# A gated cross-attention and mixture-of-experts kernel: the maximum of half of the heads is subtracted on VectorE in place of TensorE, with new instruction orders

## The chip, the cores and the metric

The kernel runs on one core of a Trainium2 chip. The metric is the device time of one execution in microseconds. The median of three runs of the kernel before is 568.79 us (568.62 to 569.88). The profile is of one further execution.

## What is computed

A batch of 128 sequences of 64 rows of width 128 (8192 rows in all) goes through one block. The reference, cut to what matters:

```python
qp, kp, vp = layernorm(x) @ Wq.T, ctx @ Wk.T, ctx @ Wv.T
kp, vp = rope(kp), rope(vp)                       # 16 heads of width 8
scores = einsum('bhqd,bhkd->bhqk', qh, kh) / sqrt(8)
weights = softmax(scores, axis=-1)                # over 64 keys
x = x + tanh(g_xattn) * (merge(weights @ vh) @ Wp.T + bp)

logits = layernorm(x) @ gate_kernel               # 8 experts, best 2 of them
w = softmax(top_k(logits, 2))
y = sum over the two experts of w * ((silu(z @ w0) * (z @ w1)) @ wo)
x = x + tanh(g_ffn) * y
```

## The kernel before

**Tiles and stages.** The rows are cut into 64 tiles of 128 (two sequences each). In the first stage, attention, every tile passes through all five engines; its two best experts are found, and its normalised rows are written by indirect DMA (GpSimd) to a list per expert in HBM (`lists`). In the second stage the lists are read in tiles of 256 rows (68 expert tiles), each goes through one expert's two layers, and an indirect DMA scatters the rows to `results`. At the end the two results of a row are fetched and added to `x1`.

**The order of the work** is written by hand. Every engine has a function `attention_step(s)`: a list of pieces of work in the order in which the engine's queue gets them, each for tile `s + offset` (`if t := ATT_PE.at(s, 3)` is tile s + 3). `Pipeline` unrolls 8 steps in a loop, with single steps before and after it. Engines meet only in semaphores: `wait_for(eng, sem, t)` waits until the semaphore has been raised for tile t; `back=2` waits for two tiles earlier, which guards a buffer or a PSUM bank.

**The softmax of a tile** goes in two halves of 8 heads (`h` = 0 and 1), each in a PSUM tensor `psH[h]` of two banks. In each bank columns 0 to 255 hold scores (rows are queries; 4 heads by 64 keys), columns 256 to 511 the turned probabilities. The steps:

- `scores` (TensorE, L468): 8 matmuls per half, keys masked by head (`kmask`, VectorE, L1004) against `qT`.
- `maxima` (VectorE, L959): maximum over the 64 keys, into `mx`.
- `shift` (TensorE, L474): a matmul of minus the identity with the broadcast `mx` adds the negated maxima onto the scores in PSUM, 2 per half.
- `exponentials` (ScalarE, L686): from PSUM into `ex`, with the layer norm's `rs` as scale.
- `turn` (TensorE, L482): four 128x128 transposes of `ex` into columns 256 to 511 of the same banks.
- `probabilities` (ScalarE, L690): copy of these to `pT` in SBUF. The next tile's scores of this half wait for it.
- PV (TensorE, L549): 16 products with `v9`, whose column of ones gives the denominators, into `psG`; VectorE takes the reciprocal (L997) and the product (L999) into `on`.

Then `on` is transposed (L496), copied (`oT`, L708), and multiplied with the output weights (L524) on top of the residual (L513) in `psO`. VectorE adds the bias: first the router's logits (L965), then the row `x1` (L966).

**Other pieces.** TensorE transposes the input rows of both x and context (L503, L504) and makes keys and values (L493) and queries (L488). VectorE multiplies by cosine and sine (L1029, L1039); GpSimd adds the two (`kvr`, L1211); TensorE turns the keys (L568); ScalarE copies the values (L741). For the layer norms VectorE gathers statistics (L980, L1009, L1015, L1023), GpSimd forms the reciprocal roots (L1198, L1200), and ScalarE normalises `x1` into `zp` (L680). Once in four tiles VectorE and GpSimd work out the routing: the experts' one-hot comparison `oh` (L969), `gap`, `chosen`, `place` (from a TensorE count of earlier rows, L452, L453), `hit` (L942), the weights (L949, L950) and the destinations (L955). The list scatters are L1162, the result scatters L1225. The first table of expert tiles (`first_table`, L848 on) is worked out in pieces, one a step, after tile 48.

PSUM has eight banks: `psH` two by two, `psX` (transposed inputs, turned keys), `psK` (keys and values), `psO` (queries, attention product), `psG` (transposed output, PV, places).

Of the kernel before, what the change touches and what calls it, by code (L numbers as in the profile page):

```python
# [7 lines left out]
F32R = mybir.dt.float32r  # L8
# [116 lines left out]
def flamingo_block(nc, A, out):  # L125
    with ExitStack() as ctx:
# [48 lines left out]
        mx = sb("mx", [P, H], F32R)  # L175
# [42 lines left out]
        shift_ps, exp_done = [sem(f"shift_ps{h}") for h in range(2)], [sem(f"exp_done{h}") for h in range(2)]  # L218
# [46 lines left out]
        psA, psB = [psH[0][:, 0, :], psH[0][:, 1, :]], [psH[1][:, 0, :], psH[1][:, 1, :]]  # L265
        psZ, psY = [psX, psK], [psO, psG]
# [63 lines left out]
        with nc.Block() as block:  # L330
# [114 lines left out]
            def _(pe):  # L445


                def places(t):
# [3 lines left out]
                    pe.matmul(psG[:, 384:384 + 4 * E], lower[:, :], chosen[:, :, :], start=True, stop=False)  # L452
                    pe.matmul(psG[:, 384:384 + 4 * E], allone[:, :], before[:, :, :], start=False, stop=True).then_inc(place_ps, 4)  # L453

                def count():
                    pe.matmul(psG[:, 0:E], allone[:, :], before[:, 0, :], start=True, stop=True).then_inc(count_ps, 1)

                def busy(n, into):

                    for _ in range(n):  # L460
                        pe.transpose(into, ident[:, :], ident[:, :])

                def attention_step(s):
                    def scores(t, h):
                        for b in range(2):
                            for g in (2 * h, 2 * h + 1):
                                r, c = slice(32 * g, 32 * g + 32), slice(b * S, (b + 1) * S)
                                last = pe.matmul(psH[h][c, g % 2, 0:256], qT[r, t.buf(2), c], kmask[r, t.buf(2), :, c],  # L468
                                                 start=True, stop=False, skip_group_check=True)
                        last.then_inc(s_ps[h], 1)  # L470

                    def shift(h):
                        for g in (2 * h, 2 * h + 1):
                            last = pe.matmul(psH[h][:, g % 2, 0:256], minus[:, :],  # L474
                                             mx[:, 4 * g:4 * g + 4].unsqueeze(2).broadcast_to([P, 4, S]),
                                             start=False, stop=True, skip_group_check=True)
                        last.then_inc(shift_ps[h], 1)
# [7 lines left out]
                    def queries(t):  # L485
                        wait_for(pe, xc_sb, t)
                        wait_for(pe, x1_done, t, back=3)
                        pe.matmul(psO[:, 0:P], wT[:, 0, :], xcT[:, t.buf(8), 0:P], start=True, stop=True).then_inc(q_ps, 1)  # L488

                    if t := ATT_PE.at(s, 4):  # L490
                        wait_for(pe, xc_sb, t)
                        wait_for(pe, rope_done, t, back=1)
                        pe.matmul(psK[:, 0:2 * D], xcT[:, t.buf(8), P:2 * P], wT[:, 1:3, :], start=True, stop=True).then_inc(kv_ps, 1)  # L493
                    if t := ATT_PE.at(s, 1):
                        wait_for(pe, on_done, t)
                        pe.transpose(psG[:, 0:P], on[:, t.buf(2), :], ident[:, :]).then_inc(oT_ps, 1)  # L496
                    if t := ATT_PE.at(s, 2):
                        wait_for(pe, exp_done[1], t)
                        turn(t, 1)
                    if t := ATT_PE.at(s, 5):  # L500
                        rows_in(pe, t)
                        wait_for(pe, k_sb, t, back=2)
                        pe.transpose(psX[:, 0:P], xring[:, t.buf(4), :], ident[:, :])  # L503
                        pe.transpose(psX[:, P:2 * P], cring[:, t.buf(4), :], ident[:, :]).then_inc(xc_ps, 1)  # L504
                    if t := ATT_PE.at(s, 2):
                        wait_for(pe, exp_done[0], t)
                        turn(t, 0)
                    if t := ATT_PE.at(s, 1):
                        if u := ATT_PE.at(s, 3):
                            wait_for(pe, q_sb, u)  # L510
                        if static(s, -1):
                            pe.wait_ge(logit_ready, 4)
                        pe.matmul(psO[:, 368:368 + XW], xcT[:, t.buf(8), 0:P], idg[:, :], start=True, stop=False, skip_group_check=True)  # L513
                    if (t := ATT_PE.at(s, -1)) and t.buf(4) == 3:
                        wait_for(pe, oT_sb, t, back=-2)
                        places(t)
                    if static(s, EARLY + 2):
                        pe.wait_ge(oT_sb, EARLY + 4)
                        pe.wait_ge(before_done, EARLY)
                        pe.wait_ge(place_done, EARLY)  # L520
                        count()
                    if t := ATT_PE.at(s, 1):
                        wait_for(pe, oT_sb, t)
                        pe.matmul(psO[:, 368:368 + XW], oT[:, t.buf(2), :], wTg[:, :], start=False, stop=True, skip_group_check=True).then_inc(attn_ps, 1)  # L524
                    if t := ATT_PE.at(s, 3):
                        if static(s, -3):
                            pe.wait_ge(wT_sb, 2)
                        wait_for(pe, k_sb, t)
                        wait_for(pe, q_sb, t)
                        wait_for(pe, p_sb[1], t, back=1)  # L530
                        scores(t, 1)
                    if t := ATT_PE.at(s, 3):
                        wait_for(pe, p_sb[0], t, back=1)
                        scores(t, 0)
                    if t := ATT_PE.at(s, 2):
                        wait_for(pe, v9_done, t)
                        wait_for(pe, p_sb[0], t)
                        wait_for(pe, p_sb[1], t)
                        wait_for(pe, oT_sb, t, back=1)
                        if static(s, -2):  # L540
                            pe.wait_ge(logit_ready, 4)
                        if (n := ATT_PE.at(s, -1)) and n.buf(4) == 3:
                            wait_for(pe, place_done, n)
                        if static(s, EARLY + 2):
                            pe.wait_ge(early_table, 1)
                        for n in range(PAIRS):
                            for b in range(2):
                                o = n % 4 * P + b * S
                                last = pe.matmul(psG[b * S:(b + 1) * S, P + n * VW:P + n * VW + VPAD], pT[:, t.buf(2), n // 4, o:o + S],  # L549
                                                 v9[:, t.buf(4), b, n * VW:n * VW + VPAD], start=True, stop=True)  # L550
                        last.then_inc(pv_ps, 1)
                    if t := ATT_PE.at(s, 3):
                        if static(s, -3):
                            busy(6, psO[:, 128:256])
                        wait_for(pe, mx_done[1], t)
                        shift(1)
                    if static(s, -4):
# [5 lines left out]
                        busy(3, psH[1][:, 1, 256:384])  # L563
                    if t := ATT_PE.at(s, 4):
                        wait_for(pe, kvr_done, t)
                        if u := ATT_PE.at(s, 5):
                            wait_for(pe, xc_sb, u)
                        pe.transpose(psX[:, 256:384], kvr[:, t.buf(2), 0:D], ident[:, :]).then_inc(kT_ps, 1)  # L568
                        if not static(s, -4):
                            queries(t)  # L570
                    if t := ATT_PE.at(s, 3):
                        wait_for(pe, mx_done[0], t)
                        shift(0)
# [37 lines left out]
                def experts_step(s):  # L611
# [5 lines left out]
                    if static(s, 2):  # L617
                        pe.wait_ge(y_sb, 2)
                        places(Tile(8, None, NT - 1))
                    if static(s, 6):  # L620
                        pe.wait_ge(y_sb, 6)
                        pe.wait_ge(before_done, NT)
                        count()
# [3 lines left out]
                attention_step((None, ATT_PE.first))  # L627
# [12 lines left out]
                pe.wait_ge(wT_sb, 1)  # L640
                attention_step((None, ATT_PE.first + 1))
# [3 lines left out]
                ATT_PE.run(pe, attention_step, since=ATT_PE.first + 2, until=NT - 4)  # L645

                for n in (q_sb, k_sb):
                    pe.wait_ge(n, NT)
                rows_turned((None, -2))
                rows_turned((None, -1))  # L650
                attention_step((None, NT - 3))
                for n in (exp_done[0], exp_done[1], p_sb[0], p_sb[1]):
                    pe.wait_ge(n, NT)
                first_products((None, -1))
                attention_step((None, NT - 2))
                rows_turned((None, 0))
# [3 lines left out]
                pe.wait_ge(early_table, EARLY_READY)  # L660
                for n in (x1_done, oT_sb):
# [613 lines left out]
```

## Time and profile before

| what | us |
|---|---|
| median of three runs | 568.79 |
| the profiled execution | 573.32 |
| its span, first to last instruction | 571.2 |
| TensorE matmuls, busy | 534.0 |
| VectorE, busy | 406.4 |
| ScalarE, busy | 426.4 |
| GpSimd, busy | 374.2 |

The mean granted clock of TensorE is 0.983 of full speed. Attention takes the time from about 12 to 345 us, the experts from about 341 us on. A row of an order of time has: start in us, length in us, engine, line, operation, output and inputs, the count of merged instructions, and in brackets the engine's idle time ahead of it with what ended it.

### The profile page before, as it was taken

The numbers are of one execution on the slowest core, as the hardware profiler recorded it, in microseconds if no ns is written. First come the engines' busy times: TensorE is split into PE (matmuls) and PEld (weight loads), VectorE is DVE, ScalarE is ACT, GpSimd is POOL, SyncE is SP. The second block draws the span as 40 slices with busy tenths as digits, with TensorE's granted clock in tenths as the row PEclk, the third lists the DMA queues.
The fourth block names the chain that finished last, engine by engine and source line by source line (L and its number), as shares of the span: only waits on it lengthen the run. The fifth ranks groups of instructions, "written<-read, shape, count | busy, mean of one in ns | idle before, by whom it ended". The sixth has DMA issues, their size and how long they took to land. (4 is left out here: it accounts for less than half of the span.)

```text
span 571.2 us, 20958 instructions
## 1 busy us (share of the span) xinstructions
PE 534.0 (93%) x6121; PEld 468.5 (82%) x6122; DVE 406.4 (71%) x1418; ACT 426.4 (75%) x1098; POOL 374.2 (66%) x516
## 2 busy tenths in 40 slices
PE   6999999999999999999999999998989999999850
PEld 5888888888888888888888878887879999998840
DVE  5789988989998998998999975474333333335653
ACT  3788898889888888888999886655556667777630
POOL 3224767677676776777776766777777776666560
PEclk9999999999999999999999999999999999999995
DMA  3721121111111111212112221324333333349977
GB/s 88 216 83 40 54 61 50 46 60 42 48 58 51 55 46 46 60 46 63 48 49 64 68 68 35 97 79 143 119 100 100 107 103 93 94 138 268 296 207 220
DMA packets 64242, 52.98 MB, mean 93 GB/s; under 512 B 8607, under 2 KB 60064, under 8 KB 64176
## 3 DMA queue, kind: packets, MB, share of 16 engines
q1 hardware_dynamic: 46848, 30.86, 19.2%
q0 software_dynamic: 8448, 16.93, 8.9%
q10 hardware_dynamic: 8880, 4.39, 2.6%
q8 instruction: 32, 0.52, 0.4%
q14 instruction: 34, 0.28, 0.2%
HBM read 29.44 MB, written 23.22 MB: 92 GB/s over the span
## 5 line engine op out<-in xcount | busy, mean ns | idle before, releaser
L1225 POOL DMA_INDIRECT results<-ys,zin x136 | 136.8, 1006 | 53.5 <-issue 40.9
L1162 POOL DMA_INDIRECT lists<-zp,dest x128 | 128.4, 1003 | 48.1 <-issue 39.8
L591 PE MATMUL psH<-zT,wcur 128*128 128x128 f32 (+1 forms) x760 | 130.9, 321 | 2.7 <-ACT wcur L749 2.7
L591 PEld LDWEIGHTS psH<-zT,wcur 128*128 128x128 f32 x760 | 109.5, 191 | 10.2 <-ACT wcur L749 3.7
L1066 DVE TENSOR_TENSOR hm<-psH,hs 128x512 f32<-128x512 f32 x68 | 47.0, 691 | 93.7 <-PE psH L591 50.2
L686 ACT ACTIVATE ex<-psH,rs 128x512 f32<-128x512 f32 x128 | 81.3, 685 | 30.1 <-PE psH L474 29.9
L959 DVE TENSOR_REDUCE mx<-psH 128x8 fp32r<-128x512 f32 x128 | 81.7, 679 | 6.1 <-PE psH L468 6.1
L549 PEld LDWEIGHTS psG<-v,pT 128*64 128x64 f32 x2048 | 64.9, 138 | 24.7 <-issue 24.7
L690 ACT COPY pT<-psH 128x512 f32<-128x512 f32 x128 | 75.1, 588 | 3.9
L482 PE MATMUL psH<-ident,ex 128*128 128x128 f32 x512 | 76.9, 273 | 0.3 <-ACT ex L686 0.3
L749 ACT COPY wcur<-w 128x512 f32 x95 | 56.0, 617 | 25.1 <-issue 15.7
L549 PE MATMUL psG<-v,pT 128*64 128x64 f32 x2048 | 73.7, 225 | 0.3 <-ACT pT L690 0.3
L1211 POOL TENSOR_TENSOR kvr<-ropA,ropB 128x256 f32<-128x256 f32 x64 | 46.5, 727 | 30.4 <-DVE ropB L1039 29.2
L741 ACT COPY v<-kvr 64x64 f32<-64x64 f32 x256 | 63.3, 247 | 2.2
L482 PEld LDWEIGHTS psH<-ident,ex 128*128 128x128 f32 x512 | 59.3, 140 | 6.3 <-ACT ex L686 1.4
L474 PE MATMUL psH<-mx,minus 128*128 128x256 f32 x256 | 61.5, 323 | 1.9 <-DVE mx L959 1.8
L468 PE MATMUL psH<-kmask,qT 32*64 32x256 f32 x1024 | 58.5, 403 | 0.1
L756 ACT ACTIVATE hs<-psH 128x512 f32<-128x512 f32 x68 | 40.3, 592 | 6.5 <-PE psH L591 6.2
L474 PEld LDWEIGHTS psH<-mx,minus 128*128 128x128 f32 x256 | 38.6, 190 | 7.2 <-DVE mx L959 3.6
L1004 DVE TENSOR_TENSOR kmask<-psX,hmask 128x512 f32<-128x512 f32 x64 | 43.8, 685 | 0.7 <-PE psX L568 0.7
L680 ACT ACTIVATE zp<-x,nmr,rs 128x256 f32 (+1 forms) x64 | 38.5, 601 | 3.4 <-DMA lists<-zp,dest 1.5
L493 PE MATMUL psK<-wT,xcT 128*128 128x256 f32 x128 | 38.7, 384 | 0.6 <-issue 0.2
(166 smaller groups left out, 977.1 us busy)
## 6 DMA issues: line engine op xcount, KB each, us to landing
yy<-results SPq DMA_DIRECT2D x16, 512.0 KB, 4.8
zin<-lists SPq DMA_DIRECT2D x41, 130.0 KB
out_dram<-x ACTq DMA_DIRECT2D x16, 256.0 KB
xring<-in_x_dram SPq DMA_DIRECT2D x31, 128.0 KB
cring<-in_ctx_dram SPq DMA_DIRECT2D x31, 128.0 KB
zin<-lists SPq DMA_DIRECT2D x54, 65.0 KB
results<-ys,zin POOLq DMA_INDIRECT x136, 2.5
w<-in_L_ffn_w_kernel_dram SPq DMA_DIRECT2D x2, 1024.0 KB, 7.4
```

The costliest lines, as they stand in the source:

```text
L468: last = pe.matmul(psH[h][c, g % 2, 0:256], qT[r, t.buf(2), c], kmask[r, t.buf(2), :, c], start=True, stop=False, skip_group_check=True)
L474: last = pe.matmul(psH[h][:, g % 2, 0:256], minus[:, :], mx[:, 4 * g:4 * g + 4].unsqueeze(2).broadcast_to([P, 4, S]), start=False, stop=Tr ...
L482: last = pe.transpose(psH[h][:, n // 2, o:o + P], ex[:, t.buf(2), h, n * P:(n + 1) * P], ident[:, :])
L549: last = pe.matmul(psG[b * S:(b + 1) * S, P + n * VW:P + n * VW + VPAD], pT[:, t.buf(2), n // 4, o:o + S], v9[:, t.buf(4), b, n * VW:n * V ...
L591: last = pe.matmul(bank[t.buf(2)][:, k * ET + c.start:k * ET + c.stop], wcur[:, t.buf(2), h, a, k * P:(k + 1) * P], zT[:, t.buf(2), c], st ...
L686: nc.scalar.activation(ex[:, t.buf(2), h, :].rearrange("p (g c) -> p g c", g=2), psH[h][:, :, 0:256], ACT.Exp, scale=rs[:, t.buf(4) // 2, ...
L690: nc.scalar.copy(pT[:, t.buf(2), h, :].rearrange("p (g c) -> p g c", g=2), psH[h][:, :, 256:512]).then_inc(p_sb[h], 1)
L741: last = nc.scalar.copy(dst, src)
L749: last = nc.scalar.copy(wcur[:, t.buf(2), h, :, :], w01[:, bass.ds(n, 1), :, :].squeeze(1))
L959: nc.vector.tensor_reduce(mx[:, 8 * h:8 * h + 8].rearrange("p (g n) -> p g n", g=2), psH[h][:, :, 0:256].rearrange("p g (n k) -> p g n k", ...
L1162: nc.gpsimd.indirect_dma_start(lists, bass.IndirectOffsetOnAxis(ap=dest[:, t.buf(4), j:j + 1], axis=0), zp[:, t.buf(4), j, :], None).then_ ...
L1225: nc.gpsimd.indirect_dma_start(results, bass.IndirectOffsetOnAxis(ap=zin[:, t.buf(8), h, D:D + 1].bitcast(U32), axis=0), ys[:, t.buf(8), h ...
```

## The change

**The second half's maximum is subtracted by VectorE.** `shift` on TensorE remains for half 0 alone. For half 1, VectorE's `maxima` writes to `mxd`, and a new VectorE `tensor_tensor` takes the scores from `psH[1]`, subtracts the broadcast maxima and writes `sd` in SBUF; ScalarE's exponential of half 1 reads `sd`. The semaphore `shifted` takes the place of `shift_ps[1]`; the next tile's scores of half 1 wait for it, no longer for the probability copy.

**PSUM is dealt out anew.** Half 1's turned probabilities get `psG` to themselves. PV moves beside keys and values in `psK`, the transposed output to `psO`, the places and the count to `psX` (in the experts' stage `psO`). In the experts' stage the same banks are dealt out in another order.

**The order of every `attention_step` is new**, and so are some offsets: keys, values and rope are made one tile further ahead, the attention product comes a step later, the maxima are the last of VectorE's step, GpSimd's scatters come one step earlier and both together, its rope addition is first. Some pieces of the start and of the hand-over to the experts are moved (expert products go into TensorE's step NT - 3).

The core of the diff:

```diff
-ATT_PE = Pipeline(NT, behind=1, ahead=5, unroll=8, steady=5, turns=5)
-ATT_DVE = Pipeline(NT, behind=2, ahead=6, unroll=8, steady=7, turns=5)
-ATT_ACT = Pipeline(NT, behind=7, ahead=1, unroll=8, steady=12, turns=5)
-ATT_POOL = Pipeline(NT, behind=6, ahead=5, unroll=8, steady=11, turns=5)
+ATT_PE = Pipeline(NT, behind=2, ahead=5, unroll=8, steady=6, turns=5)
+ATT_DVE = Pipeline(NT, behind=2, ahead=5, unroll=8, steady=7, turns=5)
+ATT_ACT = Pipeline(NT, behind=6, ahead=1, unroll=8, steady=11, turns=5)
+ATT_POOL = Pipeline(NT, behind=5, ahead=5, unroll=8, steady=10, turns=5)
...
-        mx = sb("mx", [P, H], F32R)
+        mx = sb("mx", [P, 8], F32R)
+        mxd = sb("mxd", [P, 8])
+        sd = sb("sd", [P, HALF])
...
-        psA, psB = [psH[0][:, 0, :], psH[0][:, 1, :]], [psH[1][:, 0, :], psH[1][:, 1, :]]
-        psZ, psY = [psX, psK], [psO, psG]
+        psA, psB = [psH[1][:, 0, :], psH[0][:, 0, :]], [psH[1][:, 1, :], psH[0][:, 1, :]]
+        psZ, psY = [psX, psG], [psK, psO]
...
-                    def shift(h):
-                        for g in (2 * h, 2 * h + 1):
-                            last = pe.matmul(psH[h][:, g % 2, 0:256], minus[:, :],
+                    def shift():
+                        for g in range(2):
+                            last = pe.matmul(psH[0][:, g, 0:256], minus[:, :],
                                              mx[:, 4 * g:4 * g + 4].unsqueeze(2).broadcast_to([P, 4, S]),
                                              start=False, stop=True, skip_group_check=True)
...
                             o = 256 + n % 2 * P
-                            last = pe.transpose(psH[h][:, n // 2, o:o + P], ex[:, t.buf(2), h, n * P:(n + 1) * P], ident[:, :])
+                            into = psG[:, n * P:(n + 1) * P] if h else psH[0][:, n // 2, o:o + P]
+                            last = pe.transpose(into, ex[:, t.buf(2), h, n * P:(n + 1) * P], ident[:, :])
...
+                    if t := ATT_DVE.at(s, 2):
+                        wait_for(dve, mx_done[1], t)
+                        wait_for(dve, exp_done[1], t, back=1)
+                        nc.vector.tensor_tensor(sd[:, :].rearrange("p (g n k) -> p g n k", g=2, k=S),
+                                                psH[1][:, :, 0:256].rearrange("p g (n k) -> p g n k", k=S),
+                                                mxd[:, :].rearrange("p (g n) -> p g n", g=2).unsqueeze(3).broadcast_to([P, 2, 4, S]),
+                                                ALU.subtract).then_inc(shifted, 1)
...
-                        nc.scalar.activation(ex[:, t.buf(2), h, :].rearrange("p (g c) -> p g c", g=2), psH[h][:, :, 0:256],
+                        nc.scalar.activation(ex[:, t.buf(2), h, :].rearrange("p (g c) -> p g c", g=2),
+                                             sd[:, :].rearrange("p (g c) -> p g c", g=2) if h else psH[0][:, :, 0:256],
                                              ACT.Exp, scale=rs[:, t.buf(4) // 2, t.buf(2):t.buf(2) + 1]).then_inc(exp_done[h], 1)
```

The new orders, by offset from the step (before the colon), in place of the diff's long hunks. "Per 4" is done for one tile in four.

```
TensorE  5: inputs turned | 2: shift of half 0 | 0: residual, attention product (wait q_sb, oT_sb)
         3: keys turned (waits for xc_sb of tile 5) | 5: keys and values (waits on_done, 4 back)
         1: output turned (waits x1_done, 1 back) | 2: turn of half 0 | -2: places, per 4 | 2: turn of half 1
         4: queries (wait oT_sb, 3 back) | 3: scores 1 (wait shifted, 1 back) | 3: scores 0 | 2: PV (waits rope_done of tile 5)
VectorE  1: reciprocal, on | 2: subtraction into sd | 4: aggregate, every other | -1: oh, per 4 | 0: logits, x1
         5: input statistics, every other | 3: kmask | 0: statistics, top | 5: sine product | 0: aggregate
         0: gap, per 4 | -2: place, per 4 | first table | 5: cosine product | -2: hit, weights, per 4
         -1: means, every other | -2: destinations, per 4 | 0: index | 0: idf, per 4 | -1: chosen, per 4 | 3: maxima 1 | 3: maxima 0
ScalarE  1: xcT | -2: exponentials 0, then 1 | -3: oT | -6: half gaps, per 4 | -2: probabilities 0, then 1
         0: qT | -1: values | -6: normalised
GpSimd   4: rope addition | -2: token numbers, per 4 | 0, 3: reciprocal roots | -2: count, per 4 | -5: both scatters
         -1: running counts and gaps, per 4
```

In the old orders, quoted below with the kernel's functions or above in words, the same offsets were: VectorE's maxima 2 and rope 4; TensorE's keys and values 4, output transpose and attention product 1, places -1; GpSimd's scatters -6; ScalarE's normalising -7.

## Rows read from the trace of the kernel before

**Rows 1.** Table of stretches, core 0: stretch, length, busy time of each engine, clock.
```profile
180.00:200.00 20.00, 19.80 (x290) 16.70 (x288) 18.33 (x75) 17.48 (x50) 13.79 (x22) 1.00 0.17 53
440.00:500.00 60.00, 60.00 (x474) 58.14 (x473) 22.05 (x42) 42.19 (x96) 43.22 (x45) 1.00 0.35 100
```

**Rows 2.** Order of time, TensorE, an attention step and a later row.
```profile
184.00 0.49 PE L474 MATMUL psH<-mx,minus 128*128 128x256 f32 x2
184.33 0.27 PE L568 MATMUL psX<-ident,kvr 128*128 128x128 f32 x1
184.44 0.39 PE L488 MATMUL psO<-xcT,wT 128*128 128x128 f32 x2
...
184.88 0.60 PE L493 MATMUL psK<-wT,xcT 128*128 128x256 f32 x2
185.32 0.27 PE L496 MATMUL psG<-ident,on 128*128 128x128 f32 x1
185.43 0.60 PE L482 MATMUL psH<-ident,ex 128*128 128x128 f32 x4
...
186.08 0.60 PE L482 MATMUL psH<-ident,ex 128*128 128x128 f32 x4
186.52 0.40 PE L513 MATMUL psO<-idg,xcT 128*128 128x136 f32 x2
186.75 0.40 PE L524 MATMUL psO<-wTg,oT 128*128 128x136 f32 x2
187.08 0.94 PE L468 MATMUL psH<-kmask,qT 32*64 32x256 f32 x16
187.95 1.15 PE L549 MATMUL psG<-v,pT 128*64 128x64 f32 x32
189.29 0.49 PE L474 MATMUL psH<-mx,minus 128*128 128x256 f32 x2 [0.20 <-DVE mx L959]
...
197.45 0.94 PE L468 MATMUL psH<-kmask,qT 32*64 32x256 f32 x16
```

**Rows 3.** Order of time, VectorE, the same stretch.
```profile
179.61 0.69 DVE L1004 TENSOR_TENSOR kmask<-psX,hmask 128x512 f32<-128x512 f32 x1
...
187.19 0.17 DVE L965 TENSOR_TENSOR logit<-psO,bpg 128x8 f32<-128x8 f32 x1 [0.47 <-PE psO L524]
187.30 0.29 DVE L966 TENSOR_TENSOR x<-psO,bpg 128x128 f32 x1
187.51 0.81 DVE L969 TENSOR_TENSOR oh<-iot,idf 128x64 f32<-128x64 f32 x1
...
188.56 1.28 DVE L959 TENSOR_REDUCE mx<-psH 128x8 fp32r<-128x512 f32 x2
...
198.18 1.29 DVE L959 TENSOR_REDUCE mx<-psH 128x8 fp32r<-128x512 f32 x2 [0.21 <-PE psH L468]
...
200.03 0.69 DVE L1004 TENSOR_TENSOR kmask<-psX,hmask 128x512 f32<-128x512 f32 x1
```

**Rows 4.** Groups by line, VectorE; the L969 row is the line's own view (min/median/max).
```profile
L959 DVE TENSOR_REDUCE mx<-psH 128x8 fp32r<-128x512 f32 x128 | 81.7, 679 | 6.1 <-PE psH L468 6.1
L1004 DVE TENSOR_TENSOR kmask<-psX,hmask 128x512 f32<-128x512 f32 x64 | 43.8, 685 | 0.7 <-PE psX L568 0.7
L863 DVE TENSOR_TENSOR early_past<-early_end,tile_no 128x328 f32<-128x328 f32 x1 | 0.5, 494 | 0.0
...
L969 DVE TENSOR_TENSOR oh<-iot,idf x16: 214/775/816, 43.7 to 346.2; 128x64 f32<-128x64 f32 x16
```

**Rows 5.** Order of time, GpSimd, the same stretch.
```profile
186.48 1.04 POOL L1200 TENSOR_TENSOR rs<-ve,mhalf 128x4 f32<-128x4 f32 x1
187.52 0.72 POOL L1211 TENSOR_TENSOR kvr<-ropA,ropB 128x256 f32<-128x256 f32 x1
```

**Rows 6.** Order of time at the hand-over, ScalarE and GpSimd.
```profile
347.46 0.63 ACT L763 ACTIVATE ys<-psO,zin 128x128 f32<-128x128 f32 x2 [1.16 <-PE psO L607]
355.44 1.00 POOL L1225 DMA_INDIRECT results<-ys,zin  x1 [0.30 <-issue]
```

More of the change, by code:

```diff
@@ L451, in places, with count @@
                     wait_for(pe, place_done, t, back=4)
[L452 to L456, printed above, removed]
+                    pe.matmul(into[:, 384:384 + 4 * E], lower[:, :], chosen[:, :, :], start=True, stop=False)
+                    pe.matmul(into[:, 384:384 + 4 * E], allone[:, :], before[:, :, :], start=False, stop=True).then_inc(place_ps, 4)
+                def count(into):
+                    pe.matmul(into[:, 416:416 + E], allone[:, :], before[:, 0, :], start=True, stop=True).then_inc(count_ps, 1)
                 def busy(n, into):
@@ L461, in busy, with inputs_turned, keys_values, queries @@
                         pe.transpose(into, ident[:, :], ident[:, :])
+                def inputs_turned(t):
+                    rows_in(pe, t)
+                    wait_for(pe, k_sb, t, back=3)
+                    pe.transpose(psX[:, 0:P], xring[:, t.buf(4), :], ident[:, :])
+                    pe.transpose(psX[:, P:2 * P], cring[:, t.buf(4), :], ident[:, :]).then_inc(xc_ps, 1)
+                def keys_values(t):
+                    wait_for(pe, xc_sb, t)
+                    wait_for(pe, rope_done, t, back=1)
+                    wait_for(pe, on_done, t, back=4)
+                    pe.matmul(psK[:, 0:2 * D], xcT[:, t.buf(8), P:2 * P], wT[:, 1:3, :], start=True, stop=True).then_inc(kv_ps, 1)
+                def queries(t):
+                    wait_for(pe, xc_sb, t)
+                    wait_for(pe, oT_sb, t, back=3)
+                    pe.matmul(psO[:, 0:P], wT[:, 0, :], xcT[:, t.buf(8), 0:P], start=True, stop=True).then_inc(q_ps, 1)
                 def attention_step(s):
@@ L500, in attention_step @@
[L500 to L508, printed above, removed]
+                    if t := ATT_PE.at(s, 5):
+                        if (n := ATT_PE.at(s, -3)) and n.buf(4) == 3:
+                            wait_for(pe, place_done, n)
+                        if static(s, EARLY + 4):
+                            pe.wait_ge(early_table, 1)
+                        inputs_turned(t)
@@ L526, in attention_step @@
                         if static(s, -3):
[L527 to L556, printed above, removed]
+                            busy(3, psH[1][:, 1, 256:384])
+                        if u := ATT_PE.at(s, 5):
+                            wait_for(pe, xc_sb, u)
+                        wait_for(pe, kvr_done, t)
+                        pe.transpose(psX[:, 256:384], kvr[:, t.buf(2), 0:D], ident[:, :]).then_inc(kT_ps, 1)
                     if static(s, -4):
@@ new lines, in attention_step @@
+                    if t := ATT_PE.at(s, 2):
+                        wait_for(pe, exp_done[1], t)
+                        wait_for(pe, p_sb[1], t, back=1)
+                        turn(t, 1)
+                    if (t := ATT_PE.at(s, 4)) and not static(s, -4):
+                        queries(t)
+                    if t := ATT_PE.at(s, 3):
+                        if static(s, -3):
+                            pe.wait_ge(wT_sb, 2)
+                        wait_for(pe, k_sb, t)
+                        wait_for(pe, q_sb, t)
+                        wait_for(pe, shifted, t, back=1)
+                        scores(t, 1)
@@ new lines, in attention_step @@
+                    if t := ATT_PE.at(s, 3):
+                        wait_for(pe, p_sb[0], t, back=1)
+                        scores(t, 0)
+                    if static(s, NT - 3):
+                        pe.wait_ge(place_done, NT - 4)
+                        rows_turned((None, -2))
+                        first_products((None, -1))
+                    if t := ATT_PE.at(s, 2):
+                        wait_for(pe, v9_done, t)
+                        if u := ATT_PE.at(s, 5):
+                            wait_for(pe, rope_done, u)
+                        wait_for(pe, p_sb[0], t)
+                        wait_for(pe, p_sb[1], t)
+                        for n in range(PAIRS):
+                            for b in range(2):
+                                o = n % 4 * P + b * S
+                                last = pe.matmul(psK[b * S:(b + 1) * S, 2 * D + n * VW:2 * D + n * VW + VPAD], pT[:, t.buf(2), n // 4, o:o + S],
+                                                 v9[:, t.buf(4), b, n * VW:n * VW + VPAD], start=True, stop=True)
+                        last.then_inc(pv_ps, 1)
@@ L1102, in _ @@
                 experts_step((None, 2))
-                rows(Tile(8, None, NT - 1))
+                rows(Tile(8, None, NT - 1), psO)
                 experts_step((None, 3))
```

351 lines of the change are left out of this document (174 added, 177 removed).

## The prediction

> **What bounds the kernel now.** I read the table of stretches first, then the order of time of TensorE, VectorE and GpSimd over one stretch, the groups by line, and last the hand-over to the experts. Between 180 and 200 us TensorE is busy for 19.80 of 20 us, VectorE for 18.33, ScalarE for 17.48; between 440 and 500 us, in the experts, TensorE for all 60 [rows 1]. The granted clock is 1.00, the upper of its two levels, in both.
>
> One attention step of TensorE runs without a gap: from the first subtraction (184.00) to the next step's (189.29) the starts follow one another, and only the last shows a wait of 0.20 for VectorE's maximum [rows 2]. Without that wait it is about 5.0 us. Four steps of VectorE, from one key masking to the fourth after, last 200.03 - 179.61 = 20.42 us, 5.105 a step [rows 3]. The 0.3 us over four clean steps is one event: the one-hot comparison L969 took 0.81 us [rows 3], though its shortest took 0.214 and its median 0.775 [rows 4], and the maxima that TensorE waits for come behind it. It started at 187.51, when GpSimd's addition of the rope halves ran from 187.52 for 0.72 us [rows 5]. So TensorE is the bound, and VectorE sits right below it: in an ordinary step it waits only ahead of the logits, 0.47 us [rows 3].
>
> **What TensorE loses.** The pair of subtractions for the second half goes. From its start to the next start is 184.33 - 184.00 = 0.33 us [rows 2], so TensorE's step falls to 5.0 - 0.33 = 4.7 us. Were VectorE free, 58 full steps would give back 58 x 0.4 = 23 us. It isn't.
>
> **What VectorE gains.** One subtraction of 128x512 from PSUM with a broadcast operand in SBUF. The nearest row is the key masking of the same form and size, 685 ns [rows 4]; as the next instruction starts some 0.08 us before such a one ends (187.30 + 0.29, next 187.51 [rows 3]), it takes 0.61 us of the queue. Lower end 0.58, upper end 0.69 (no overlap). Four steps of VectorE: busy now 18.33/20 x 20.42 = 18.7 us. Off goes 0.08 for each of some six waits, behind which an instruction can't overlap its forerunner: 0.5; off goes 0.6 for L969 if it meets no GpSimd addition; on come 4 x 0.61 = 2.44. That is 20.0 us, with 19.8 to 20.3 for the bounds: 5.0 a step, and no wait left in it. This replaces TensorE's 5.0 as the floor, so the 0.33 is nearly all spent.
>
> **Whether VectorE can run without waits.** The scores of the first half still go round through TensorE. From the start of the scores to the maxima 198.18 - 197.45 = 0.73 us [rows 2, 3]; two maxima 1.28 [rows 3]; 0.05 to the subtraction (188.56 + 0.68 for the first maximum, then 189.29) [rows 2 to 4]. Then the new order of TensorE: subtraction 0.33, attention product 187.08 - 186.52 = 0.56, key transpose 0.11, keys and values 0.44, output transpose 0.11, two turns of 0.44 each, queries two passes of 0.11 [rows 2]. Sum 4.71 us, under 5.0. The output transpose has a new wait, for the residual row `x1` of the tile before: VectorE starts the logits 0.44 us behind the product and ends x1 0.40 later [rows 2, 3], just when TensorE comes there; in steps where an aggregation or the comparison stands ahead of the logits it is 0.1 to 0.15 late, with both turns and the scores queued behind it. So the round is 4.7 to 4.85. The routing work (nine instructions in four tiles, some 1.0 us at 0.11 each) and the input statistics fall unevenly on the four steps: of VectorE's 20.0 they get about 5.2, 5.1, 5.0 and 4.8 (an estimate), and the later of queue and round gives 5.2 + 5.1 + 5.0 + 4.85 = 20.15. PV now comes behind both score halves, and its 1.15 us [rows 2] end about when VectorE wants the denominators: 0 to 0.14 a step. I take 20.25, against 20.42: -0.17 in four steps, over 14.5 such groups **-2.5 us**.
>
> **The rest of the edit.** The second half's scores now wait for the VectorE subtraction of the tile before, done early in the step, where they waited for its probability copy; the turned probabilities have psG to themselves, PV goes beside the keys in psK, the output transpose to psO, places to psX, and each gets a wait for its bank's reader. By the round above all are met before TensorE arrives; uncovered, each would hold the scores by its lateness. The exponential of the second half reads SBUF. No row shows that price; ScalarE is idle for 2.5 of 20 us [rows 1], so up to 0.6 us a step is hidden, and behind it stand the two probability copies. ScalarE's new order costs nothing on the same cover; beyond it the first to be late would be the transposed input, on which the keys' transpose now waits. The attention product one step later lengthens the drain by some 3 us, which expert products pulled ahead fill. On GpSimd, the rope addition goes first and both scatters, one step sooner, last; the software DMAs are the same number, and the reciprocal roots move ahead of them. SP's list is untouched, and its loads still wait for x1. The experts' banks are renamed only: TensorE stays full there [rows 1], nothing.
>
> The first routing table is some twelve VectorE instructions in a handful of steps; four are about half a microsecond as L863 [rows 4], the others 0.2: 2.5 to 3.4 us, hitherto inside VectorE's waits. Half of it comes out now: **+1 us** (0 to 3).
>
> At the hand-over GpSimd still issues list scatters until its first result scatter at 355.44, though the first results were written from 347.46 for 0.63 [rows 6]: 7 us of backlog. It is mostly the last four tiles' eight scatters, behind their destinations, and that stays; one step less depth saves part: **-1 us** (0 to -5).
>
> **Sum.** -2.5 + 1 - 1 = -2.5 on the profiled execution's 573.32 (span 571.2 plus 2.1 around it): 570.8. The median of the runs shown, 568.79, stands 4.5 lower, so I forecast **566.3 us**, with a range of its own of 563 to 570.
>
> **A rule to weigh.** What the rows show is the pair of L969 and L1211, above. The Trainium skill, SBUF — State Buffer, Who interferes with whom, says that a VectorE instruction with two SBUF inputs and a GpSimd instruction that reads SBUF exclude each other for a whole instruction, and that one SBUF input at most escapes. The trace agrees: 0.81 beside the addition, 0.214 at best. By it the new subtraction, one operand in PSUM, is safe at 0.61, and the orders decide the four others.
>
> **Rivals.**
> *A, slower: the lock moves.* In the new orders another comparison of two SBUF operands (the hits, the chosen experts, or the negated means) falls beside GpSimd's addition (0.72) or its power (1.04) [rows 5]. VectorE is saturated, so each meeting costs in full. For: hits are issued right where GpSimd's power comes free; two meetings in four steps cost 0.6 to 1.2. Against: the 0.6 of L969 may go at the same time. It decides from 0.2 us in four steps on, where my gain is used up. At 0.6: 14.5 x 0.6 = 8.7, so 575. The skill's rule of the paragraph above is this mechanism.
> *B, slower: the round is the bound.* If waits for x1, the transposed input or PV add 0.25 to the step throughout, four steps last 21.2: 14.5 x 0.8 = +11.6 against before, so 580. Against it are the 0.15 to 0.3 us of slack in my sums.
> *C, faster: VectorE keeps its bare sum.* 19.9 in four steps: -0.52 x 14.5 = -7.5, so 561.
> *D, faster: GpSimd's backlog goes.* Result scatters start as soon as results are there, 4 to 5 us earlier, and the experts' loads behind them: 562.
> *E, no change:* TensorE's 0.33 only becomes waiting, four steps stay at 20.4: 569.
>
> **How the numbers follow.** About 0.2%, 1.1 us, is what a measurement of this kernel can tell from no change. My forecast 0.40, of it 0.27 faster, 0.06 the same, 0.07 slower; A 0.20, of which 0.03 ends within the same; B 0.10; C 0.14; D 0.09; E 0.07, 0.04 of it the same and 0.03 slower. Faster 0.27 + 0.14 + 0.09 = 0.50; same 0.06 + 0.03 + 0.04 = 0.13; slower 0.07 + 0.17 + 0.10 + 0.03 = 0.37. The range takes in C and D at one end, A at the other, and leaves out the ends of B and the depths of C: 559 to 578.
>
> **What would show it.** In the trace after: TensorE's attention step with a gap of 0.3 to 0.4 us, VectorE busy 9.7 tenths or more; the new subtraction at 0.68 to 0.70 us; four key maskings 20.0 to 20.5 apart; the comparison L969's successor near 0.21. Comparisons of 0.6 us and more elsewhere would be A, VectorE idle ahead of the maxima or the logits B. The first result scatter less than 5 us behind the first results would be D. I am wrong if the four steps differ by over 0.6 from 20.25, or if the experts' stage, not the attention, carries the difference.

## The result and the profile after

The kernel after takes **580.23 us** (median of 10 runs, 576.92 to 582.12) where the kernel before takes 568.51 in the same comparison: a ratio of 1.0197, 95% interval 1.0166 to 1.0228. The forecast was 566.3 with a range of 559 to 578; it was wrong in sign, and the time lies above the range. One of the four executions of run 5 below, 592.02 us, fell into a slower state, and the numbers of that run leave it out.

The profiled execution of after has a span of 579.7 us. First the table of stretches, to set beside [rows 1], columns as there:

```profile
180.00:200.00 20.00, 17.43 (x221) 13.47 (x219) 15.62 (x64) 14.96 (x39) 12.62 (x18) 0.91 0.16 48
200.00:220.00 20.00, 19.70 (x284) 15.37 (x282) 19.61 (x80) 18.71 (x50) 13.28 (x21) 1.00 0.16 50
```

Two neighbouring stretches of the same work differ by 2.3 us of TensorE and 4 us of VectorE, and the clock with them. The second one is what the prediction described: VectorE full, TensorE nearly so. The first holds something else. VectorE's order of time shows it; beside [rows 3] read the key maskings and what stands between them:

```profile
140.92 0.68 DVE L1019 TENSOR_TENSOR kmask<-psX,hmask 128x512 f32<-128x512 f32 x1
...
146.22 0.26 DVE L989 RECIPROCAL rden<-psK 128x16 f32<-128x16 f32 x1 [2.15 <-issue]
...
184.81 0.68 DVE L1019 TENSOR_TENSOR kmask<-psX,hmask 128x512 f32<-128x512 f32 x1
...
190.40 0.26 DVE L989 RECIPROCAL rden<-psK 128x16 f32<-128x16 f32 x1 [2.44 <-issue]
190.69 0.29 DVE L991 TENSOR_TENSOR on<-psK,rden 128x128 f32<-128x128 f32 x1
190.90 0.68 DVE L996 TENSOR_TENSOR sd<-psH,mxd 128x512 f32<-128x512 f32 x1
...
229.02 0.68 DVE L1019 TENSOR_TENSOR kmask<-psX,hmask 128x512 f32<-128x512 f32 x1
...
234.55 0.26 DVE L989 RECIPROCAL rden<-psK 128x16 f32<-128x16 f32 x1 [2.39 <-issue]
```

Once in eight steps VectorE does nothing for 2.15 to 2.48 us ahead of the reciprocal of the denominators, and the releaser is "issue": it waits for no semaphore that the profile shows. The reciprocal is the first instruction of VectorE's step, and every eighth one is the first behind the back edge of its loop (the jump from the end of the loop's body to its start). With five turns the loop has four back edges. Eight steps last 184.81 - 140.92 = 43.89 and 229.02 - 184.81 = 44.21 us. Behind the pause TensorE shows long matmuls (its order of time, beside [rows 2]):

```profile
191.13 0.67 PE L475 MATMUL psK<-wT,xcT 128*128 128x256 f32 x2 [2.05 <-DVE on L991]
192.13 0.44 PE L542 MATMUL psO<-ident,on 128*128 128x128 f32 x1 [0.33 <-DVE x L1013]
192.37 1.06 PE L502 MATMUL psH<-ident,ex 128*128 128x128 f32 x4
193.22 1.06 PE L502 MATMUL psG<-ident,ex 128*128 128x128 f32 x4
...
198.92 0.60 PE L502 MATMUL psH<-ident,ex 128*128 128x128 f32 x4
```

Four transposes take 1.06 us in place of 0.60. The table of stretches has the granted clock there: still the upper level (1.00, 2.4 GHz) during the pause, in which TensorE was busy for 1.08 of 2.40 us, then 0.73 on the mean. The lower level (1.2 GHz) stands alone from 192.40 to 194.40 (0.50), when TensorE is busy throughout again.

```profile
188.00:190.40 2.40, 1.08 (x9) 0.82 (x7) 0.00 (x0) 1.24 (x3) 1.19 (x2) 1.00 0.10 31
190.40:196.80 6.40, 5.34 (x62) 4.01 (x62) 4.52 (x19) 3.81 (x10) 2.61 (x4) 0.73 0.15 44
192.40:194.40 2.00, 2.00 (x11) 2.00 (x9) 1.53 (x10) 0.94 (x3) 0.72 (x2) 0.50 0.00 0
```

The page's list of DMA queues says what "issue" may be. The queue of instruction packets, of after and then of before (packets, MB, share):

```profile
q14 instruction: 53, 0.43, 0.3%
```

```profile
q14 instruction: 34, 0.28, 0.2%
```

A packet is 0.43 MB / 53 = 8 KB. Between 110 and 260 us, where every engine goes round in its loop, before has no such packet and after has 16. One of these lies inside the pause shown above (the queue's line for 187.9 to 190.4 us):

```profile
q14 instruction: 1, 0.01, 1.2%
```

The queue does not say for which engine a packet is; the experiments do.

The groups of VectorE, by tile or line (columns: minimum, median, maximum in ns, then first and last start), beside [rows 4]:

```profile
L996 DVE TENSOR_TENSOR sd<-psH,mxd x64: 678/680/681, 16.0 to 348.5; 128x512 f32<-128x512 f32 x64
L1008 DVE TENSOR_TENSOR oh<-iot,idf x16: 207/216/439, 46.3 to 362.2; 128x64 f32<-128x64 f32 x16
L964 DVE TENSOR_TENSOR hit<-oh,place x16: 211/214/225, 53.4 to 371.0; 128x64 f32<-128x64 f32 x16
L1019 DVE TENSOR_TENSOR kmask<-psX,hmask x64: 661/676/692, 12.2 to 344.6; 128x512 f32<-128x512 f32 x64
```

The new subtraction costs what was forecast, and the one-hot comparison's 775 ns median has become 216 with no other comparison in its place. The last row gives the length of the attention: 344.6 - 12.2 = 332.4 us, where before it was 333.3 - 11.3 = 322.0:

```profile
L1004 DVE TENSOR_TENSOR kmask<-psX,hmask x64: 673/681/693, 11.3 to 333.3; 128x512 f32<-128x512 f32 x64
```

So the loss is in the attention, and the four back edges of the loop hold it.

### The profile page after: what moved, and what is told of

Same layout as the page of the kernel before. It is cut to its first block, busy times and chain, and to the rows that moved or that the text cites. A ratio compares the mean times of both kernels' runs of the same rounds, so it can differ in the third digit from the quotient of the medians.

```text
span 579.7 us, 20945 instructions
## 1 busy us (share of the span) xinstructions
PE 531.7 (92%) x5995; PEld 444.4 (77%) x5996; DVE 424.8 (73%) x1482; ACT 436.1 (75%) x1098; POOL 373.7 (64%) x516
## 4 chain that ended last, share of the span: by engine, by line
PE 61%; issue 13%; DVE 10%; DMA 5%; POOL 4%; ACT 2%; SPq 2%; ACTq 1%; DVEq 1%; POOLq 1%
PE psH L604 14%; PE psK L584 8%; PE psH L487 5%; PE psH L502 4%; PE psG L502 4%; PE psK L620 4%; PE psK L475 3%; PE psO L620 3%; POOL results L1253 3%; PE psH L493 3%; PE psO L542 3%; DVE mx L981 2%; PE psX L468 2%; PE psO L480 2%; DVE sd L996 2%
## 5 line engine op out<-in xcount | busy, mean ns | idle before, releaser
L584 PEld LDWEIGHTS psK<-v,pT 128*64 128x64 f32 x2048 | 65.1, 138 | 26.7 <-issue 26.7
L584 PE MATMUL psK<-v,pT 128*64 128x64 f32 x2048 | 73.8, 225 | 1.1 <-DVE ropA L1050 1.1
L695 ACT ACTIVATE ex<-sd,rs 128x512 f32<-128x512 f32 x64 | 45.7, 713 | 8.3 <-DVE sd L996 8.3
L981 DVE TENSOR_REDUCE mxd<-psH 128x8 f32<-128x512 f32 x64 | 44.2, 691 | 9.5 <-PE psH L487 9.1
L487 PE MATMUL psH<-kmask,qT 32*64 32x256 f32 x1024 | 48.3, 414 | 0.0
L695 ACT ACTIVATE ex<-psH,rs 128x512 f32<-128x512 f32 x64 | 44.0, 687 | 4.6 <-PE psH L493 2.5
L703 ACT COPY pT<-psH 128x512 f32<-128x512 f32 x64 | 37.5, 586 | 10.3 <-PE psH L502 9.1
L981 DVE TENSOR_REDUCE mx<-psH 128x8 fp32r<-128x512 f32 x64 | 43.5, 680 | 0.0
L996 DVE TENSOR_TENSOR sd<-psH,mxd 128x512 f32<-128x512 f32 x64 | 43.5, 680 | 0.0
L502 PE MATMUL psG<-ident,ex 128*128 128x128 f32 x256 | 41.0, 285 | 0.0
```

The lines of the kernel that those rows point to most:

```text
L502: last = pe.transpose(into, ex[:, t.buf(2), h, n * P:(n + 1) * P], ident[:, :])
L584: last = pe.matmul(psK[b * S:(b + 1) * S, 2 * D + n * VW:2 * D + n * VW + VPAD], pT[:, t.buf(2), n // 4, o:o + S], v9[:, t.buf(4), b, n * ...
L695: nc.scalar.activation(ex[:, t.buf(2), h, :].rearrange("p (g c) -> p g c", g=2), sd[:, :].rearrange("p (g c) -> p g c", g=2) if h else psH ...
L981: nc.vector.tensor_reduce((mxd if h else mx)[:, :].rearrange("p (g n) -> p g n", g=2), psH[h][:, :, 0:256].rearrange("p g (n k) -> p g n k ...
L996: nc.vector.tensor_tensor(sd[:, :].rearrange("p (g n k) -> p g n k", g=2, k=S), psH[1][:, :, 0:256].rearrange("p g (n k) -> p g n k", k=S) ...
```

## Experiments

The theory: the instructions of VectorE's loop do not all stay loaded, and are fetched again at each back edge. Its rivals: a back edge costs this much in any case; or the new waits and banks run dry once in eight steps. In VectorE's program, the loop of eight steps begins at instruction 257 in before and is 270 long; in after it begins at 279 and is 291 long. These are counts of VectorE's instructions in the program as built, waits and register operations included; two plain waits that follow one another become one instruction.

**1. Half the body.** VectorE's loop of after, unrolled by 4 in place of 8:

```diff
-ATT_DVE = Pipeline(NT, behind=2, ahead=5, unroll=8, steady=7, turns=5)
+ATT_DVE = Pipeline(NT, behind=2, ahead=5, unroll=4, steady=7, turns=10)
```

> The kernel after with VectorE's loop of attention steps unrolled by 4 instead of 8 (10 turns instead of 5); no instruction of a step changes. Theory 1, code: VectorE's loop of eight steps has become too long to stay loaded and is fetched again at each back edge, which is the idle time of 2.15 to 2.48 us ahead of the reciprocal once in 44 us and the rise of instruction packets from 34 to 53. Then half the body stays loaded: packets back to about 34, no idle time over 1 us ahead of the reciprocal, four steps 20.0 us throughout, and 564 to 566 us in place of 580. Theory 2, the back edge itself costs the time whatever the body: 10 back edges instead of 5, so 590 or more. Theory 3, the new bank for the turned probabilities and the waits of the new orders fall behind once in eight steps: nothing changes, 578 to 582.

Measured: **565.03 us**, ratio to before 0.9919 (0.9889 to 0.9949), 32 packets, and the reciprocal's only idle time is one wait of 3.2 us for PV, at the end of the attention (341.1 us). Key masking, by tile:

```profile
L1019 DVE TENSOR_TENSOR kmask<-psX,hmask x64: 653/675/691, 13.9 to 330.5; 128x512 f32<-128x512 f32 x64
```

With twice as many back edges the attention is 332.4 - (330.5 - 13.9) = 15.8 us shorter. This excludes a price of the back edge itself as the cause, and also the new waits and banks, which are the same in this kernel.

**2. Before with a longer body.** In each of the loop's steps, ahead of the logits:

```diff
+                    if s[0] is not None:
+                        for n, v in 2 * ((tables_in, 16), (turns_in, 32), (first_in, 32)):
+                            dve.wait_ge(n, v)
```

> The kernel before with extra waits on long-met semaphores ahead of VectorE's logits in the eight steps of its loop, 25 instructions more in a body of 270 (after has 291); no work is added, and an ordinary step waits there for 0.47 us anyway. Theory 1, code, by size: the loop is fetched again at each of four back edges, about 3.6 to 4.2 us each as in after, so 14 to 17 us more than before: 582 to 586, with about 53 instruction packets. Theories 2 and 3: the waits hide in the idle time, at most 0.1 us a step in 40 steps, so 568 to 572, with 34 packets.

Measured: 568.95 us, ratio 1.0002 (0.9981 to 1.0023), 34 packets. The theory failed in this form: a loop of 295 instructions costs nothing here, where one of 291 did in after. Length alone does not decide.

**3. Before with half the body** (unroll=4, turns=10).

> The kernel before with VectorE's loop unrolled by 4 (10 turns). It is the control of the first run. Theory 1: the loop of before stays loaded already, so nothing to gain: 568 to 570. Theory 2, back edges cost the time: five more of them, 3.6 us or more each where the step has no slack: 575 to 585. A gain of over 2 us would say that a part of the gain of the first run has nothing to do with the change.

Measured: 569.54 us, ratio 0.9998 (0.9975 to 1.0022). There is nothing to gain in before, so the gain of run 1 belongs to the change.

**4. The loop begun two steps later.**

```diff
-ATT_DVE = Pipeline(NT, behind=2, ahead=5, unroll=8, steady=7, turns=5)
+ATT_DVE = Pipeline(NT, behind=2, ahead=5, unroll=8, steady=9, turns=5)
```

> The kernel after with VectorE's loop begun two steps later (steady 9 instead of 7): the body keeps its 291 instructions and stands 64 instructions further on in the program. A packet of instructions is 8 KB, 128 instructions. Theory 1a, code, by size: the body is too long wherever it stands: 578 to 582, 53 packets. Theory 1b, code, by position: the body lies over one block of 128 more than the old one, and moving it by half a block ends that: 564 to 566, about 34 packets. Theory 3: 578 to 582 with four stalls at the same tiles rather than two steps later.

Measured: **565.76 us**, ratio 0.9934 (0.9908 to 0.996), 33 packets. The body is as long as in after; only its place differs (343 for 279). This is what theory 1b said. Three key maskings, each eight steps behind the last, the row of all of them, and the table of stretches:

```profile
123.02 0.68 DVE L1019 TENSOR_TENSOR kmask<-psX,hmask 128x512 f32<-128x512 f32 x1
...
163.02 0.68 DVE L1019 TENSOR_TENSOR kmask<-psX,hmask 128x512 f32<-128x512 f32 x1
...
203.02 0.68 DVE L1019 TENSOR_TENSOR kmask<-psX,hmask 128x512 f32<-128x512 f32 x1
```

```profile
L1019 DVE TENSOR_TENSOR kmask<-psX,hmask x64: 659/677/690, 12.4 to 329.9; 128x512 f32<-128x512 f32 x64
```

```profile
160.00:180.00 20.00, 19.71 (x298) 15.37 (x282) 19.68 (x80) 18.75 (x51) 14.79 (x23) 1.00 0.17 53
```

From 123.02 to 203.02 are sixteen steps, 80.00 us, 20.0 for four.

**5. The loop of before, moved.** Waits that are long met, ahead of VectorE's first statistics:

```diff
+                for _ in range(22):
+                    for n, v in ((zero_ready, 3), (wq_in, 16), (ident_ready, 2), (route_ready, 5)):
+                        dve.wait_ge(n, v)
```

> The kernel before with 44 instructions (waits that are long met) ahead of the attention on VectorE, whose loop so begins at instruction 301 of its program instead of 257; nothing in the loop changes, and VectorE waits at that place in the start for 1.75 us anyway. Worked out from the runs so far: of the loops begun at 257 (270 and 295 long), 279 (291 long) and 343 (291 long) only the one at 279 is fetched again, so a loop stays loaded if it touches two blocks and not if it touches three, and the first boundary lies some 26 to 64 instructions behind 279 less a block. Theory 1b, code, by position: 301 with 270 puts the loop before over one boundary more, and before shows the stalls of after: four back edges of 3.6 to 4.2 us, 583 to 588, about 53 instruction packets and idle time near 2.4 us ahead of the first instruction of VectorE's loop. Rival, something of the new orders is needed for the stall: 568 to 571, about 34 packets.

Measured: **586.20 us** (median of three; 583.15 and 588.65 are the others), ratio 1.0273 (1.0221 to 1.0325), 55 packets. The kernel before loses 17.5 us by the medians, 15.5 by the ratio, with not one instruction of its loop changed. VectorE's waits by line (us in total, times, longest), and one of the four places, now ahead of the logits, the first instruction in before's loop:

```profile
DVE logit L968 <- issue: 11.2, 4, 2.9
```

```profile
196.44 0.17 DVE L968 TENSOR_TENSOR logit<-psO,bpg 128x8 f32<-128x8 f32 x1 [2.91 <-issue]
```

Nothing of the new orders is needed for the pause. No engine's loop begins at another step than in before, so the pause is no meeting of several engines' back edges either. One piece of the expectation's working does not come out: from the runs up to then the boundary lies 17 to 34 instructions behind 279, not 26 to 64, and only most of these places foretell the pause at 301.

**6. TensorE kept busy in the pause.** Ahead of the keys and values in the step behind the back edge:

```diff
+                    if s[0] is not None and s[1] == 1:
+                        busy(18, psG[:, 0:P])
```

> The kernel after with 18 transposes of the identity on TensorE, about 2.0 us, in the one step of its loop in which it waits for VectorE's stalled product; their result is overwritten unread. Theory 1, first half of each loss the fetch (2.4 us of VectorE idle), second half TensorE's granted clock, which falls to 0.82 and 0.83 behind the wait, so that its four transposes take 1.06 instead of 0.60 us: with TensorE kept busy the clock stays at 1.00, each of the four losses falls from about 3.9 to 2.4, and the run takes 573 to 576. Rival, the second half is the refilling of the pipeline, or another fetch, and not the clock: transposes at 0.60, but 578 to 582. Rival, the clock falls all the same, or the transposes come on top: 580 to 588.

Measured: 576.37 us, ratio 1.0111 (1.0069 to 1.0154), 580.23 - 576.37 = 3.9 us less than after and just above the 573 to 576 of theory 1. TensorE's order of time, the table of stretches, and two key maskings eight steps apart:

```profile
189.70 2.13 PE L463 MATMUL psG<-ident 128*128 128x128 f32 x18
191.77 0.67 PE L475 MATMUL psK<-wT,xcT 128*128 128x256 f32 x2
192.77 0.30 PE L544 MATMUL psO<-ident,on 128*128 128x128 f32 x1 [0.33 <-DVE x L1015]
192.91 0.60 PE L502 MATMUL psH<-ident,ex 128*128 128x128 f32 x4
```

```profile
180.00:200.00 20.00, 19.39 (x261) 15.12 (x261) 17.14 (x73) 16.37 (x44) 13.06 (x18) 1.00 0.16 48
```

```profile
143.00 0.67 DVE L1021 TENSOR_TENSOR kmask<-psX,hmask 128x512 f32<-128x512 f32 x1
...
185.60 0.68 DVE L1021 TENSOR_TENSOR kmask<-psX,hmask 128x512 f32<-128x512 f32 x1
```

The clock holds at 1.00 and the transposes take 0.60. Eight steps fall from 44.0 to 42.6 us (185.60 - 143.00). So of the 4.0 us that each back edge costs, about 2.6 are the pause and 1.4 the clock. Four times 1.4 is more than the 3.9 gained, because in the first of the five turns no pause hides the idle transposes: VectorE waits there for the keys behind them (1.14 us), and the eight steps take 1.5 us more than in after.

**7. The new orders without the subtraction**, on run 4. VectorE's subtraction is taken out, and TensorE gets it back behind the first half's:

```diff
                         wait_for(pe, mx_done[0], t)
                         shift()
+                        wait_for(pe, mx_done[1], t)
+                        shift_second()
...
-                        wait_for(pe, shifted, t, back=1)
+                        wait_for(pe, exp_done[1], t, back=1)
                         scores(t, 1)
```

> The fourth kernel (after, loop begun two steps later, 565.8) with the subtraction of the second half put back on TensorE: two matmuls behind those of the first half, the exponential from PSUM, the second half's scores waiting for the exponential instead; VectorE's 0.60 us a step goes. It tells what the subtraction itself is worth beside the new orders. Theory A, the subtraction is the gain (TensorE's step falls from 5.0 to 4.7 and VectorE's 5.0 is the floor): TensorE is at 5.0 to 5.1 again, the ninth key masking after another follows 40.2 to 41.2 us later instead of 40.0, and the run takes 566 to 570. Theory B, the new orders and the bank of its own are the gain: VectorE's queue has 0.6 us of slack, eight steps take 39.5 to 40.2, and the run takes 562 to 566. Rival C, in these orders the maxima come last, and TensorE waits for the second half's as well: over 42 us for eight steps, over 575.

Measured: 577.03 us, ratio 1.0143 (1.0113 to 1.0173), with 34 packets and no pause. The table of stretches, and what TensorE waits for the maxima in the whole run (us in total, times, longest):

```profile
160.00:180.00 20.00, 19.79 (x276) 15.63 (x278) 16.91 (x74) 17.64 (x47) 13.82 (x21) 1.00 0.15 46
```

```profile
PE psH L492 <- DVE mx L989: 1.1, 4, 0.4
```

TensorE is full, VectorE idle for 3.1 of 20 us, and eight steps take 161.89 to 203.67, 41.78 us:

```profile
161.89 0.67 DVE L1020 TENSOR_TENSOR kmask<-psX,hmask 128x512 f32<-128x512 f32 x1
...
203.67 0.68 DVE L1020 TENSOR_TENSOR kmask<-psX,hmask 128x512 f32<-128x512 f32 x1
```

No theory got both parts right. The mechanism is A's, a full TensorE, but eight steps and the time lie above A's ranges. The time is in the range of C, but C's mechanism is not there: TensorE waits for the maxima four times, 1.1 us in all. B is out. The new orders and banks alone cost 577.03 - 568.67 = 8.4 us against before, and the subtraction on VectorE is worth 577.03 - 565.76 = 11.3 us in these orders. Why TensorE's step is longer than in before (5.22 for 41.19 / 8 = 5.15) was not tried.

**8. The loop begun four steps later** (steady=11).

> The kernel after with VectorE's loop begun four steps later (steady 11), 131 instructions further on, at 410. It tells the size of the blocks. Theory 1b with blocks of 256 instructions, two of which stay loaded: 410 with 291 lies over two blocks, as 343 does: 564 to 567, about 35 packets. With blocks of 128 (one packet), of which three stay: 410 stands to a boundary as 282 does, where the loop was fetched again: 576 to 582, over 45 packets.

Measured: 580.4 us, ratio 1.019 (1.0152 to 1.0229), 53 packets. VectorE's waits by line:

```profile
DVE rden L989 <- issue: 8.7, 4, 2.2
```

The loop stands 67 instructions further on than in run 4, and the pause is back. Up to run 7 blocks of 256 instructions, two of which stay, would have fitted as well; this run decides. Blocks of 128 instructions, the size of one packet, fit all nine kernels of the table if a boundary lies about 50 instructions behind a multiple of 128 (46 to 57 would do) and three blocks stay; blocks of 32, 64, 256 or 512 fit with no boundary and no number of blocks. It is a fit to these runs. (Run 6 has VectorE's program of after.)

```
kernel            begins  long  blocks touched  packets  us
before              257    270        3           34     568.9
2 before, longer    257    295        3           34     568.95
3 before, half      257    139        2           33     569.54
after               279    291        4           53     580.23
1 after, half       279    150        2           32     565.03
4 after, +64        343    291        3           33     565.76
5 before, +44       301    270        4           55     586.20
7 orders alone      322    274        3           34     577.03
8 after, +131       410    291        4           53     580.4
```

The Trainium skill, Runtime: NRT & Kernel Launch, Instruction fetch mechanics, says that a taken branch whose target is not in the engine's window of two pages forces a fetch before execution goes on. Runs 1, 4, 5 and 8 agree with it, and so does the packet inside the pause of 2.44 us. It also gives pages of 256 instructions in 16 KiB (so that 8 KB are 128) and room for 512 in most engines; by that, with a boundary that fits the other kernels, 410 is as good a place as 343 (expectation of run 8: 564 to 567). The measured 580.4 and the 8 KB of a packet speak for the smaller block here. How the fetch works inside was not tried.

## Why the prediction was wrong

**The step that failed** is the sum of VectorE's step ("That is 20.0 us, with 19.8 to 20.3 for the bounds"), carried "over 14.5 such groups" as if every group were alike. It priced the new instructions by their time on the engine and put their place in the program at nothing: 22 more ahead of the loop and 21 more in it move the loop over one block boundary more. The runs showed in its place a pause at each of the four back edges: 43.89 and 44.21 us for eight steps in place of 40.0, about 4 us each time, 15.8 us in all. The prediction's own sign of being wrong is there: four steps with a pause take about 24 us, not 20.25. No rival named this mechanism. A and B are out: no comparison takes over 0.44 us in after, and between the pauses four steps take 20.0, so neither the lock nor the round through PSUM is behind the loss. That B's price, 580, is the measured time is chance.

**The rest of the sum held**, as run 4 shows, in which only the loop's place is changed: 565.76 us against the forecast of 566.3. Term by term, run 4 against before:

- *Subtraction 0.61 us of the queue, new floor 20.0 for four steps*: right. It takes 0.68, the next instruction starts 0.60 later (190.90 to 191.50), and four steps take 20.0 with VectorE at 19.68 of 20. The 0.25 that I put on top (unevenness, the round through PSUM, PV) was not needed; rival C, the bare sum, had that part.
- *Against 20.42*: mis-sized. I read one group of four in before, 179.61 to 200.03 [rows 3]; the next one, up to the row below, takes 20.77, and eight steps last 41.19 us. The gain is 1.19 in eight steps, where I forecast 0.34.

```profile
220.80 0.69 DVE L1004 TENSOR_TENSOR kmask<-psX,hmask 128x512 f32<-128x512 f32 x1
```

- *Attention -2.5, first table +1*: first to last key masking takes 329.9 - 12.4 = 317.5 us in run 4, 322.0 in before: -4.5 with the table in it, against my -1.5. All of it comes between the 17th and the 49th key masking (160.0 us for 164.8); the other tiles, to which I gave the same gain, give none (157.5 for 157.2).
- *Start*: not in my sum. The first key masking comes at 12.4 us for 11.3, and in the other kernels with the new orders at 12.1 to 13.9: +0.8 to +2.6. That the ropes of one tile more ahead cause it was not tried.
- *Hand-over -1*: not shown. From last key masking to the end run 4 takes 235.0 us, runs 2 and 3, with before's order, 232.3 and 234.2, and before itself 237.9; a term of 1 us can't be read out of that.

So -2.5 forecast and -3.2 measured (565.76 against 568.93) agree by terms that were off in both directions, which is in part luck. **The lock** on L969 was read rightly: 775 ns median, now 216. **TensorE's side** was read rightly in kind: with the second half's subtraction it is full at 41.78 / 8 = 5.22 a step (run 7), without it VectorE is the floor at 5.0. The 5.0 that I had for TensorE before was too low; my rows give 189.29 - 184.00 - 0.20 = 5.09.

**The better version.** Runs 1 and 4 beat both kernels: 0.8 and 0.7% under before, some 2.5% under after. Their intervals overlap, and which of the two is better stays open.

## What to carry to other kernels

When a change adds instructions to an engine's unrolled loop, price the code as well: compare the instruction packets of the two profiles over a stretch that lies inside the loops, and look for idle time put down to "issue" ahead of the loop's first instruction. If it is there, halve the unrolling or move the loop by some steps before judging the change; the kernel before lost some 17 us by 44 instructions ahead of its loop that do no work. And take the period of before over a whole turn of the loop, not over one group of steps.

## What was not expected of the hardware

The pause of VectorE when its loop is fetched again is 2.06 to 2.91 us here at each back edge (after and runs 5, 6 and 8), and there is none in the six kernels whose loop, by the fit above, touches two or three blocks of 128 instructions. TensorE pays again behind it: after a wait of 2.05 us its granted clock was 0.73 over the next 6.4 us. 18 idle transposes in the pause kept it at 1.00 and gave back 1.4 us each time. The exponential from SBUF takes 712 ns at the median, from PSUM 687, so the operand's place cost ScalarE only 0.025 us a tile.
